# Beta and x reach the output in DRAM by a fill and accumulating transfers

### What does this kernel compute?

```python
xn = layernorm(x)
# attention-like term: gelu of the row, scaled by a gate from the largest cosine to an earlier row
out = gelu(xn); u = normalize(out)
seq = max over earlier rows s of u[t].u[s]          # row 0: u.ema
gate = 1 - alpha + alpha * exp(-tau * (w*seq + (1-w)*(u.ema)))
# expert term: a router picks one of 9 small two-layer networks for each row
m = k0*xn[t-1] + k1*xn[t] + k2*xn[t+1]
idx = argmax(tanh(m @ Wo1 + bo1) @ Wo2 + bo2)
e = (m @ W1[idx] + b1[idx]) @ W2[idx] + b2[idx]
ffn = layernorm(xn + e) * gamma + beta
result = x + out * gate + ffn
```

### What does the change do?

SyncE fills the whole output in DRAM with beta, a row broadcast to 1024 rows for each batch, after the loads. GpSimd then adds x to each batch by one accumulating transfer from `x_sb`. The engines form only out*gate + gamma*z, and GpSimd stores it with an accumulating transfer, two tiles at a time and single tiles in the last group. The additions of beta and the final additions are gone from VectorE and GpSimd, and SyncE no longer stores. Nearly all positions in the tables PLAN, FIRST and LAST are set anew as well; of these only two lines are shown.

```diff
 PLAN = dict(
...
-    z_invert=(7.3, 0), z_shift=(8.59, 0), affine=(8.7, 0.6), times_gamma=(8.75, 0.55), plus_beta=(9.45, 0.35),
-    gated=(9.6, 0.05), final=(10.25, 0.2), share=(-3.91, 0), fetch=(-1.81, 0), fetch_tail=(-0.59, 0),
+    z_shift=(8.06, 0), affine=(8.57, 0.6), times_gamma=(8.74, 0.12), gated=(10.6, 0.35), store=(9.81, 0.61),
+    share=(-3.8, 0), fetch=(-2.15, 0), fetch_tail=(-0.96, 0), ema_norm=(-15.41, 0), tap_max=(-17.55, 0),
...
# SyncE
             for n in range(1, B):
                 sp.dma_start(x_sb[:, n], xv[n]).then_inc(x_loaded[n - 1], 16)
+            for n in range(B):
+                sp.dma_start(out[n], beta.partition_broadcast(T)).then_inc(beta_laid[n], 16)
...
-            run({"share": share, "fetch": fetch, "fetch_tail": fetch_tail, "final": final})
-            sp.wait_ge(stored, 16 * (NG * B * GT + GT) // 2)
+            run({"share": share, "fetch": fetch, "fetch_tail": fetch_tail})
...
# GpSimd
+            def add_x(n):
+                pool.wait_ge(beta_laid[n], 16)
+                for i in range(0 if n else NT // 2):
+                    pool.wait_ge(x0_loaded[i], 16)
+                if n:
+                    pool.wait_ge(x_loaded[n - 1], 16)
+                pool.dma_start(ov[n], x_sb[:, n], accum_op=ALU.add).then_inc(x_laid[n], 16)
+
+            def store(G, i):
+                b, g = divmod(G, NG)
+                t = g * GT + i
+                if g == 0 and i == 1:
+                    pool.wait_ge(x_laid[b], 16)
+                if G == NG * B - 1:
+                    pool.wait_ge(gated, GT * G + i + 1)
+                    pool.dma_start(ov[b, :, t:t + 1], out_sb[:, b, t:t + 1], accum_op=ALU.add).then_inc(stored, 16)
+                elif i % 2:
+                    pool.wait_ge(gated, GT * G + i + 1)
+                    pool.dma_start(ov[b, :, t - 1:t + 1], out_sb[:, b, t - 1:t + 1],
+                                   accum_op=ALU.add).then_inc(stored, 16)
...
-                nc.gpsimd.tensor_tensor(z[:, g, i], z[:, g, i], gam[:, :], ALU.mult).then_inc(w_gamma, 1)
-
-            def plus_beta(G, i):
...
-                nc.gpsimd.tensor_tensor(z[:, g, i], z[:, g, i], bet[:, :], ALU.add).then_inc(w_affine, 1)
-
-            def final(G, i):
...
+                nc.gpsimd.tensor_tensor(z[:, g, i], z[:, g, i], gam[:, :], ALU.mult).then_inc(w_affine, 1)
...
+            pool.wait_ge(stored, 16 * (NG * B * GT + GT) // 2)
...
# VectorE
                 if G >= NG:
-                    dve.wait_ge(pool_result if i % 2 else result_ready, (G - NG) * GT // 2 + i // 2 + 1)
+                    dve.wait_ge(gated, Y - NG * GT + 1)
...
-            def plus_beta(G, i):
+            def gated_(G, i):
+                b, g = divmod(G, NG)
+                t, Y = g * GT + i, GT * G + i
+                dve.wait_ge(gate_ready, b + 1)
                 if on_vector(G, i):
                     dve.wait_ge(last_gamma, i + 1 - GT // 2)
...
                 else:
                     dve.wait_ge(w_affine, Y + 1)
-                dve.wait_ge(gated, Y + 1)
-                tt(out_sb[:, b, t], out_sb[:, b, t], z[:, g, i], ALU.add).then_inc(result_ready, 1)
+                stt(out_sb[:, b, t], out_sb[:, b, t], gate[:, b, t:t + 1], z[:, g, i],
+                    ALU.mult, ALU.add).then_inc(gated, 1)
```

More of the change, by code:

```diff
@@ L38 @@
 PLAN = dict(
[L40 to L51, removed]
-    z_invert=(7.3, 0), z_shift=(8.59, 0), affine=(8.7, 0.6), times_gamma=(8.75, 0.55), plus_beta=(9.45, 0.35),
-    gated=(9.6, 0.05), final=(10.25, 0.2), share=(-3.91, 0), fetch=(-1.81, 0), fetch_tail=(-0.59, 0),
+    add_x=(-3, 0), row_stats=(-14.45, 0.2), variance=(-13.11, 0.26), invert=(-16.05, 0.15), shift=(-10.61, 0.6),
@@ new lines @@
+    norm=(-9.46, 0.48), transpose=(-8.25, 0.45), gelu=(-8.75, 0.4), square=(-8.58, 0.45), keep_x=(-7.85, 0.5),
+    bound_ss=(-5.82, 0), invert_ss=(-5.24, 0.51), tap0=(-5.73, 0.74), tap1=(-5.55, 0.95), tap2=(-4.94, 0.8),
+    mix_hi=(-3.6, 0.7), mix_lo=(-4.08, 0.58), unit=(-3.11, 0.2), unit_turn=(-2.88, 0.3), unit_hi=(-2.66, 0.35),
+    unit_lo=(-2.75, 0.3), inv=(-1.29, 0), ema_dot=(3.3, 0), ema_sum=(4.35, 0), sim=(0.2, 0.65),
+    sim_max=(0.75, 0.65), familiar=(8.27, 0), exponent=(8.56, 0), gate=(9.73, 0), router=(-2.55, 0),
@@ new lines @@
+    tanh=(-2.04, 0), keep_h8=(-0.72, 0), scores=(-2.05, 0), argmax=(-1.89, 0), pick=(-1.74, 0),
+    keep_pick=(-1.4, 0), hidden=(-0.84, 0.75), masked=(-0.45, 0.66), high=(-0.07, 0.75), low=(-0.2, 0.6),
+    low8=(1, 0), expert=(3.5, 0.7), residual=(3.5, 0.76), z_stats=(3.67, 1.05), z_var=(7.5, 0), z_invert=(7.3, 0),
+    z_shift=(8.06, 0), affine=(8.57, 0.6), times_gamma=(8.74, 0.12), gated=(10.6, 0.35), store=(9.81, 0.61),
+    share=(-3.8, 0), fetch=(-2.15, 0), fetch_tail=(-0.96, 0), ema_norm=(-15.41, 0), tap_max=(-17.55, 0),
@@ new lines @@
+    tap_scale=(-17.21, 0), constants=(-7.9, 0), w_max=(-9.76, 0), w_scale=(-6.72, 0), w1_high=(-7.22, 0),
+    w1_low=(-6.31, 0), w2_high=(-2.94, 0), w2_low=(-6.14, 0),
+)
+FIRST = dict(
+    PLAN,
+    add_x=(-0.62, 0), row_stats=(-31.9, 0.12), variance=(-29.01, 0.05), invert=(-25.96, 0), shift=(-22.57, 0.62),
+    norm=(-19.53, 0.55), transpose=(-18.79, 0), gelu=(-19.39, 0.74), square=(-18.36, 0.6), keep_x=(-19.1, 0.65),
+    bound_ss=(-12.13, 0.45), invert_ss=(-11.21, 0.77), tap0=(-11.73, 0.53), tap1=(-8.25, 0), tap2=(-7.71, 0.62),
+    mix_hi=(-7.51, 0.53), mix_lo=(-8.68, 0.61), unit=(-9.02, 0.35), unit_turn=(-16.35, 1.2),
+    unit_hi=(-8.21, 0.25), unit_lo=(-7.18, 0.25), inv=(-2.42, 0), ema_dot=(0.07, 0), ema_sum=(-0.35, 0),
+    sim=(-2.35, 0.55), sim_max=(-2.65, 0.6), familiar=(6.95, 0), exponent=(7.49, 0), gate=(7.79, 0),
+    router=(-7.05, 0), tanh=(-6.15, 0), keep_h8=(-5.05, 0), scores=(-2.68, 0), argmax=(-4.85, 0.31),
+    pick=(-1.37, 0), keep_pick=(-3.72, 0), hidden=(-0.49, 0.5), masked=(-0.35, 0.6), high=(0.54, 0.44),
+    low=(-6.48, 1.6), low8=(1.31, 0), expert=(3.62, 0.75), residual=(3.25, 0.92), z_stats=(3.71, 1.05),
+    z_var=(7.17, 0), z_invert=(7.9, 0), z_shift=(8.13, 0), affine=(8.65, 0.45), times_gamma=(8.41, 0.7),
+    gated=(9.78, 0.4), store=(11.11, 0), share=(-9.52, 0), fetch=(-3.91, 0), fetch_tail=(-1.8, 0),
@@ L57 @@
 )
[L59 to L76, removed]
@@ L78 @@
 LAST = dict(
     PLAN,
[L81 to L94, removed]
@@ L95 @@
-    fetch_tail=(-3.9, 0),
+    row_stats=(-15.45, 0.1), variance=(-14.01, 0.54), invert=(-14.01, 0.25), shift=(-10.04, 0.76),
+    norm=(-8.6, 0.3), transpose=(-7.91, 0.4), gelu=(-7.9, 0.4), square=(-7.68, 0.45), keep_x=(-7.6, 0.45),
+    bound_ss=(-3.89, 0), invert_ss=(-4.33, 0.6), tap0=(-5.4, 0.6), tap1=(-5.25, 0.65), tap2=(-4.81, 0.6),
+    mix_hi=(-4.2, 0.71), mix_lo=(-5.26, 1.03), unit=(-2.84, 0.35), unit_turn=(-2.33, 0.4), unit_hi=(-1.99, 0.4),
+    unit_lo=(-1.85, 0.39), inv=(-6.42, 0), ema_dot=(3.09, 0), ema_sum=(3.35, 0), sim=(0.4, 0.65),
@@ new lines @@
+    sim_max=(0.95, 0.6), familiar=(7.78, 0), exponent=(8.09, 0), gate=(8.8, 0), router=(-3.99, 0),
+    tanh=(-3.62, 0), keep_h8=(-2.77, 0), scores=(-3.55, 0), argmax=(-2.99, 0.07), pick=(-2.2, 0),
+    keep_pick=(-1.83, 0), hidden=(-1.4, 0.55), masked=(-0.81, 0.4), high=(-0.66, 0.53), low=(-1.4, 0.75),
+    low8=(-0.22, 0), expert=(8.4, 1.05), residual=(3.68, 0.84), z_stats=(4.28, 1.45), z_var=(8.84, 0),
+    z_invert=(9.63, 0), z_shift=(13.22, 0), affine=(12.1, 1.3), times_gamma=(18.37, 0.81), gated=(18.99, 1.2),
@@ L96 @@
+    store=(19.6, 1.2), share=(-4.32, 0), fetch=(-4.28, 0), fetch_tail=(-3.84, 0), ema_norm=(-14.94, 0),
+    tap_max=(-22.75, 0), tap_scale=(-19.25, 0), constants=(-14.8, 0), w_max=(-11.3, 0), w_scale=(-8.11, 0),
+    w1_high=(-7.55, 0), w1_low=(-6.55, 0), w2_high=(-1.35, 0), w2_low=(-3.99, 0),
 )
@@ L98 @@
          "w2_low")
-FRONT = ("row_stats", "variance", "invert", "shift", "norm", "transpose", "gelu", "square", "keep_x", "bound_ss",
+FRONT = ("add_x", "row_stats", "variance", "invert", "shift", "norm", "transpose", "gelu", "square", "keep_x", "bound_ss",
          "invert_ss", "tap0", "tap1", "tap2", "mix_hi", "mix_lo", "unit_hi", "unit_lo", "unit_turn", "unit")
@@ L110 @@
     argmax="decisions", hidden="pairs", masked="blocks", high="blocks", low="pairs", expert="rows",
-    residual="rows", z_stats="rows", affine="rows", times_gamma="rows", plus_beta="rows", gated="rows",
-    final="rows",
+    residual="rows", z_stats="rows", affine="rows", times_gamma="rows", gated="rows",
+    store="rows",
 )
@@ L212, in build @@
         gam = sb("gam", [P, D])
-        bet = sb("bet", [P, D])
         amax = sb("amax", [P, 6])
@@ L298, in build @@
         w2_loaded = sem("w2_loaded")
-        result_ready = sem("result_ready")
-        pool_result = sem("pool_result")
         stored = sem("stored")
@@ L324, in build @@
         w_norm = sem("w_norm")
-        w_gamma = sem("w_gamma")
+        beta_laid = [sem(f"beta_laid{n}") for n in range(B)]
+        x_laid = [sem(f"x_laid{n}") for n in range(B)]
         w_affine = sem("w_affine")
@@ L355, in build @@
```

(40 more changed lines are left out.)

### What did one profiled run look like?

How to read it: one execution, slowest core, us unless ns; L and a number is a source line. 1 busy time by engine, 2 the same in 40 slices (tenths; PEclk the granted TensorE clock), 3 DMA queues, 4 the chain that set the end, 5 groups by cost and what they waited for, 6 DMA issues and landing times. The chain is left out here.

```text
span 277.5 us, 4372 instructions
## 1 busy us (share of the span) xinstructions
PE 199.6 (72%) x1360; PEld 126.9 (46%) x1360; DVE 224.3 (81%) x559; ACT 140.3 (51%) x335; POOL 162.9 (59%) x175
## 2 busy tenths in 40 slices
PE   0320005899699768997998699998969999797420
PEld 0210002555465446663765376665535766473310
DVE  4432836856999996999999999999996896879876
ACT  1374019377674763966486339665635541340220
POOL 3202023410947735274899647789967479579882
PEclk9999999999999997997999799999998999999985
DMA  5679200021013004000320060041005104201022
GB/s 152 134 140 355 75 0 1 0 67 35 1 38 65 0 7 95 1 2 13 106 60 0 23 155 1 1 121 57 2 0 128 50 1 102 75 0 55 24 77 76
DMA packets 20955, 15.92 MB, mean 57 GB/s; under 512 B 6322, under 2 KB 20932, under 8 KB 20932
## 3 DMA queue, kind: packets, MB, share of 16 engines
q1 hardware_dynamic: 20932, 15.64, 21.4%
HBM read 11.17 MB, written 4.46 MB: 56 GB/s over the span
## 5 line engine op out<-in xcount | busy, mean ns | idle before, releaser
L1108 PE MATMUL simP<-uT 128*128 128x512 f16 (+3 forms) x288 | 62.0, 352 | 2.7 <-DVE smax L901 2.7
L586 POOL TENSOR_TENSOR hl<-hm,hh 128x512 f16<-128x512 f32 x32 | 41.9, 1309 | 36.3 <-ACT hh L718 36.2
L1127 PE MATMUL hP<-xmT,w1h 128*128 128x512 f16 x160 | 42.0, 385 | 2.9 <-DVE hm L969 2.1
L1108 PEld LDWEIGHTS simP<-uT 128*128 128x128 f16 x288 | 27.3, 104 | 23.0 <-issue 8.6
L1167 PE MATMUL yP<-w2h,hh 128*128 128x256 f16 x128 | 35.5, 277 | 0.0
L1168 PE MATMUL yP<-w2h,hl 128*128 128x256 f16 x128 | 35.4, 277 | 0.0
L1169 PE MATMUL yP<-w2l,hh 128*128 128x256 f16 x128 | 35.3, 276 | 0.0
L1084 PE MATMUL shortP<-ident,unit_st 128*128 128x128 f32 x64 | 14.5, 334 | 26.4 <-ACT unit_st L663 24.7
L901 DVE TENSOR_REDUCE smax<-simP 128x1 f32<-128x512 f32 (+3 forms) x48 | 26.1, 544 | 4.6 <-PE simP L1108 4.6
L723 ACT ACTIVATE z<-z,zb,zr 128x256 f32<-128x256 f32 x32 | 18.2, 593 | 22.2 <-DVE zb L1005 22.1
L599 POOL TENSOR_TENSOR z<-z,gam 128x256 f32<-128x256 f32 x30 | 24.8, 831 | 7.8 <-ACT z L723 7.8
(11 more groups left out here) (145 smaller groups left out, 446.5 us busy)
## 6 DMA issues: line engine op xcount, KB each, us to landing
mask_sb<-onehots SPq DMA_DIRECT2D x16, 256.0 KB, 3.9
out<-out_sb SPq DMA_DIRECT2D x14, 256.0 KB, 2.8
x_sb<-in_L_attn_x SPq DMA_DIRECT2D x3, 1024.0 KB, 10.4
x_sb<-in_L_attn_x SPq DMA_DIRECT2D x4, 256.0 KB, 3.4
w1s<-in_L_ffn_W SPq DMA_DIRECT2D x2, 288.0 KB, 4.7
w2s<-in_L_ffn_W SPq DMA_DIRECT2D x1, 512.0 KB
mask<-onehots SPq DMA_DIRECT2D x8, 64.0 KB, 3.8
tB<-onehots SPq DMA_DIRECT2D x16, 32.0 KB, 3.0
```

What stands on the lines that cost most here:

```text
L586: nc.gpsimd.tensor_tensor(hl[:, g, q - 1], hm[:, m % 4], hh[:, g, q - 1], ALU.subtract).then_inc(lo_done, 1)
L1108: last = mm(bank[:, 0:w], u[:, i * KD + k, t * P:(t + 1) * P], u[:, j * KD + k, lo * P:hi * P], start=(n == 0), stop=(n == len(terms) - 1))
L1127: last = mm(hP[H % 2][:, :], (w1h, w1l)[i][:, k, cols], xmT[:, b % 2, j * KD + k, g * GW:(g + 1) * GW], start=(n == 0), stop=(n == len(ter ...
```

### How long did it take before?

| what | value |
|---|---|
| time, median of 3 runs | 279.18 us (276.13 to 281.72) |
| span of the profiled execution | 277.5 us |
| VectorE busy | 224.3 us (81%) |
| TensorE busy | 199.6 us (72%) |
| GpSimd busy | 162.9 us (59%) |
| ScalarE busy | 140.3 us (51%) |
| moved by transfers | 15.92 MB |

### What was expected?

VectorE was taken to set the pace around the change, with TensorE close behind. Of 11.6 + 3 us on VectorE about 10 us arrive, less 1 us at the end: 279.2 - 9 = 270 us, range 262 to 281 us.

### Did it help?

The edit cost 14.0% of the run time.

The changed kernel takes 316.87 us (median of 4 runs, 314.35 to 319.27), the kernel before 278.13 us on the same chip: a ratio of 1.140, 95% interval 1.130 to 1.150. It is slower by some 39 us. The profiled execution of after has a span of 312.4 us, that of before 277.5 us, so the traces differ by 34.9 us. Times are medians of all runs of a kernel, while the ratios leave out slow runs, those more than 1.5% above the fastest of the same kernel.

The account below looks back on a forecast made before the run.

Parts of the forecast that it names:

- The fills move 4 MB early, behind the loads, and should end before the first masks are needed.: At the start, after the loads: four fills writing beta, 4 MB in all, were to finish before the first masks are needed.
- The gain of the engines, 10 us: On VectorE: of 11.6 us of final additions removed and 3 us from faster gated additions, about two thirds, 10 us, arrive.
- The guess that the gated additions get back about 3 us: On VectorE: with less GpSimd work, the 32 gated additions each regain a third of 0.33 us, 3 us.
- The end, +1 us: Last additions and stores: additions leave, but gating waits for gamma and accumulating stores read their destination; 1 us more.
- The stated way to slower: On GpSimd: each issue holds it some 3 us, delaying subtractions and powers; about 287 us; slower by over 2% had 0.18.
- 66 and 35.8 us: On GpSimd, in the slower case: 22 issues of 3 us cost 66 us, against 35.8 us of additions removed.

### Why was the prediction wrong?

The forecast was 270 us, 9 us faster; measured were 316.9 us, 39 us slower. The main cause is the fill: four transfers that each copy one row of beta in DRAM 1024 times into the output. They moved some 70 GB/s from 31 to 87 us, and for most of that time the start of the kernel waited. Without the fills the changed kernel took 287.9 us, and the fills alone, put into the kernel before, take it from 280.6 to 310.1 us. It is not their 4 MB that cost, but how they are read and written: the same fills from a copy of beta in SBUF bring 284.1 us, 32.7 us less, and fills that read 1024 different rows from DRAM bring 289.3 us. Both of these faster fills also write the rows of the output in another order, so the repeated row is the likely reason, but it is not shown apart from the order of the writes.

Point by point:

- **"The fills move 4 MB early, behind the loads, and should end before the first masks are needed."** This is the step that failed. The kernel before fetched its first masks at 59.3 us, and the loads ran at 300 GB/s, at which 4 MB are done in 14 us; the prediction gave no rate for the fills, and none of the rows it read shows a transfer of their kind. They took 56 us, to 87.0 us. The prediction also named only the masks as what could suffer. Two waits of GpSimd, of 6.2 and 6.8 us in the kernel before, each at a change between its ordinary operations and the reduction over partitions, became 19.9 and 20.7 us, and VectorE waited behind them: the first one-hot transfer, which leads to the masks and marks the end of the start, moved from 57.8 to 81.0 us. What is moved in these waits the profile doesn't show. That the slow fill lengthens them is shown: they grew to 11.2 and 23.5 us with the fills alone in the kernel before, and were 6.7 and 7.0 us with the fill from SBUF. How it does so stays open. Then this one-hot transfer, on the queue of the fills, took 6.2 us in place of 1.5 and landed at 87.2 us, just behind the last fill. The Trainium skill, DMA: Bandwidth & Descriptors, section Queues, rings and completion order, says that each transfer engine consumes what one queue gives it in ring order, though it may finish out of that order; landings at 87.0 and 87.2 us are in line with this.
- **No term for the transfers of x.** The prediction counted what issuing them costs GpSimd, not what their 1 MB does to the small one-hot transfers beside them. With the fill from SBUF and the transfers of x cut to an eighth, the kernel fell from 284.1 to 271.9 us, so this missing term was about 12 us. Such a transfer of 1 MB lands after 9.3 us. The Trainium skill, DMA: Bandwidth & Descriptors, section Anatomy of one DMA, has a fit of 2.0 us plus bytes over 436,000 per us for GpSimd's path, an estimate of 4.4 us for 1 MB; the trace of these accumulating transfers has about twice that, and it decides.
- **The gain of the engines, 10 us.** Most of it is there once the transfers are out of the way. With the fill from SBUF and an eighth of x the kernel takes 271.9 us against 278.9 us for the one before, and the stretch from the first one-hot transfer to the last VectorE instruction goes from 217.1 to 209.4 us. The new positions of the steps are part of this; no run separates them from the work that went. The guess that the gated additions get back about 3 us was too low: they went from 24.1 to 18.2 us, 5.9 us.
- **The end, +1 us.** From the last VectorE instruction to the end it is 6.9 us, before 2.6 us, so +4.3 us. The four stores at the end take GpSimd 3.61 us to issue, where SyncE took 1.81 us, and a store of 128 KB lands in 3.5 us in place of 1.8. The prediction read additions and issues of before as one behind the other; they overlapped, the issues from 273.9 us on and the additions until 274.9 us.
- **The stated way to slower** (GpSimd, held up 3 us by each issue, delivers late: 287 us) was the wrong one: an issue took 1.19 to 1.65 us in the mean, all 22 together 27.9 us, less than the 35.8 us of GpSimd's additions that went. Nor do its own terms, 66 and 35.8 us, give the 8 us by which 287 us is slower. What it left out is that GpSimd also waits at these stores for VectorE's tiles, 17.1 us in all; what that costs, no run shows.

Along the runs the difference splits into 32.7 us for the way the fill is made, 12.2 us for the bytes of x, and -7 us for the rest of the change (271.9 against 278.9). These are steps from one kernel to the next, so that they add up to about the measured 38.7 us is no check of them.

### What carries over to other kernels?

A transfer's time does not go by its bytes alone. Four fills of 1 MB took 56 us when one DRAM row was copied over and over, and some 11 us (estimate from 357 to 384 GB/s) when the source was a copy in SBUF. Before a transfer "for free" is put into the start, find a row of a transfer of the same kind (same source pattern, same direction), or replicate the source in SBUF first. Then ask who else needs the transfers while it runs. Here waits that the profile puts down to "issue" grew, and small one-hot transfers were held up, on the same queue by the fills and from GpSimd's queue by the transfers of x; the latter cost about 12 us for 4 MB of which no engine was waiting for a byte. Engine work that is moved to the queues is only saved if the queues' small, urgent transfers don't cross it.

### What did the runs show of the hardware that was not expected?

- Four fills of 1 MB in rows of 1 KB, written to DRAM, moved some 70 GB/s when all reads were of one DRAM row (median 40.7 us from issue to landing, with the wait behind the fills ahead), 342 to 366 GB/s when they were of 1024 rows (12.1 us), and 357 to 384 GB/s when they came from 128 partitions of SBUF (11.0 us). The last two also wrote the rows in another order.
- While such a slow fill runs, GpSimd's change between ordinary operations and the reduction over partitions took 11 to 24 us in place of 6 to 10. A fill from SBUF that held the transfer engines as full, at 384 GB/s, left it at 6.7 us.
- An accumulating store of 256 KB lands in 4.3 us (plain: 2.8 us), and its issue takes 1.2 to 1.3 us on GpSimd, while the plain one took 0.40 us on SyncE's queue. The runs do not separate the accumulation from the issuing engine.
